# Turning y by transposing transfers in place of TensorE's transpositions, with one plain down product made in blocks

## The chip, the cores and the metric

The kernel runs on the 8 cores of one Trainium2 chip. Each core works on 4 of the 32 sequences and all run the same program, so no core waits for another. The metric is the device time of the slowest core, in microseconds (us).

## The reference, cut to what matters

Each sequence is 2048 tokens of 1024 features, and gets one macaron layer:

```python
x = x + 0.5 * ffn(layernorm(x))
x = x + attn(layernorm(x))
x = x + 0.5 * ffn(layernorm(x))

def ffn(x):                       # hidden size 3072, integer weights scaled by 1/127
    h = silu(x @ wg.T) * (x @ wu.T)
    return h @ wd.T

def attn(x):
    q = x @ Wq.T;  v = x @ Wv.T   # 16 heads of 64
    state = ema_scan(sigmoid(beta), v)          # along the tokens
    y = q * state
    y = (y - mean(y)) * rsqrt(var(y) + eps) * gamma + beta_ln    # over the features
    y = y * silu(x @ Wg.T)
    return y @ Wo.T
```

## The kernel before, in words

A sequence is worked in two units u of 1024 tokens. For each sequence s the engines go through the same list of stages: `ffn(s, 0)` and `ffn(s, 1)` (the first feed-forward of unit 0 and 1), then the attention layer as `vq(s, 0)`, `gates(s, 0)`, `vq(s, 1)`, `wo(s, 0)`, `gates(s, 1)`, `wo(s, 1)`, then `ffn(s, 2)` and `ffn(s, 3)`. A feed-forward f = 4s + k has two halves hs of the hidden size.

The order of the work on TensorE is a written list, `GROUPS`. One group fills one of the 8 PSUM banks; `bank_table` gives each group the bank that has been out of use longest, and TensorE waits in `bank_free` until the reader of the group that had it before is through. So TensorE can run up to 8 groups ahead of VectorE or ScalarE.

**The attention layer.** v, q and the gate come from TensorE with features on the partitions (`project`, L861), 8 matmuls of 512 columns a group, for 8 blocks m of 128 features and two halves g of 512 tokens. VectorE scans v along the tokens and multiplies by q into `Y[u]`, features x tokens (L1758, L1766; `y_out` counts). The normalisation of y is over the features, so y is turned:

- `y_to_tokens` (TensorE, L839): for each chunk c of 128 tokens eight transpositions of 128x128 fill one bank (group "yt"). They stand between the gate groups (unit 0) or the output products (unit 1), where `to_tokens` puts them.
- `y_sums` (ScalarE, L1234, L1239): reads that bank twice, once to copy it to `YT[u]` with its sum over the features, once for the sum of squares.
- `norm_y(s, u, h)` (VectorE, L1376 to L1384): for four chunks, mean and variance from the sums, a reciprocal root by small steps (`rstd`), then one subtract-and-multiply for each chunk (`yn_set`).
- `y_to_features` (TensorE, L852): eight transpositions into one bank (group "yb"), for half h of the tokens and two blocks m; `to_features` puts these groups behind certain m of `vq(s, 1)` (unit 0) or `gates(s, 1)` (unit 1).
- `affine` (ScalarE, L1218): from that bank to `Y[u]` with gamma and beta. Then `gate_y` (VectorE, L1745) multiplies by silu of the gate, and `wo` (TensorE, L1058) makes the output product; it needs half 0 of the tokens to start, and half 1 from c = 4 on.

ScalarE also makes silu of the gate in `gates` (L1254), and issues the loads of weights into the ring `RNG` (`refill`). Each engine takes its instructions in written order.

**SyncE's queue** moves the normalised x of the next stages through DRAM and back for the turn to features (`put`, `fetch` in `exchange_step`; xb<-XSM, XSM<-xb), and VectorE finishes that turn by blocks of 32x32 (L1369). In the first sequence it also stores weights that GpSimd loaded with a cast (`save`, `save_down`).

**The down product** is plain (`plain_down`, L913: 16 groups of 12 matmuls) or made of seven products of blocks (`strassen_down`, L951: 28 groups of 6 matmuls), which need sums of blocks of the weights (`sum_down`, L1412, in `WD`) and of h (`sum_h`, L1526 to L1530, in `R`). `is_plain_down` names the plain ones: feed-forward 0 in both halves, and half 1 of feed-forward 1. `down_casts` loads the integer weights for these (GpSimd, L612), and the sums made in the meantime are stored for all later feed-forwards.

Buffers that matter here: `Y[0]` lies in `H`, `YT[0]` in `R`, `Y[1]` and `YT[1]` in `WD`, the gate in `R`.

Of the kernel before, what the change touches and what calls it, by code (L numbers as in the profile page):

```python
# [48 lines left out]
def is_plain_down(f, hs):  # L49

    return (f, hs) in ((0, 0), (0, 1), (1, 1))
# [73 lines left out]
def to_features(u, m):  # L125

    at = {1: (0, 0), 2: (0, 2), 3: (1, 0), 4: (1, 2)} if u == 0 else {
        1: (0, 0), 2: (0, 2), 4: (1, 0), 5: (1, 2)}
    return [(at[m][0], at[m][1] + j) for j in range(2)] if m in at else []


def vq_groups(s, u):
    for m in range(KC):
        for kind in ("v", "q"):
            for g in range(2):
                yield (kind, s, u, m, g)
        if u == 1:
            for h, i in to_features(0, m):
                yield ("yb", s, 0, h, i)


def g_groups(s, u):
    for m in range(KC):
        for g in range(2):
            yield ("g", s, u, m, g)
        if u == 0:
            for c in to_tokens(m):
                yield ("yt", s, 0, c, 0)
        else:
            for h, i in to_features(1, m):  # L150
                yield ("yb", s, 1, h, i)
# [9 lines left out]
def wo_groups(s, u):  # L161
    for c, n in wo_order(u):
        yield ("wo", s, u, c, n)
        if u == 0 and n:
            for cy in to_tokens(c):
                yield ("yt", s, 1, cy, 0)
# [19 lines left out]
def bank_table():  # L186
# [4 lines left out]
    for no, (kind, f, hs, m, j) in enumerate(GROUPS):  # L191
# [3 lines left out]
        else:  # L195
            b = min((q for q in range(8) if q not in live), key=lambda q: last[q])
            before.append(last[b] if last[b] >= 0 else None)
            if kind in ("prod", "dprod"):
                chain[(kind, f, hs, m, j)] = b
                if j == 1:  # L200
                    assert GROUPS[last[b]][0] not in ("turn", "yt", "yb")
# [213 lines left out]
def build_program():  # L415
# [87 lines left out]

    psum_full = sem("psum_full")
# [160 lines left out]
    def _(sp):  # L665
# [41 lines left out]

        def save(*name):
# [18 lines left out]

        def save_down(j):

            sp.wait_ge(wd_summed, 10 if j in (4, 5) else 8)  # L730
            sp.dma_start(out=wd_bf[1][:, 3 * D * j:3 * D * (j + 1)], in_=d_block(j)).then_inc(wd_saved[j], 16)

        for s in range(SEQS):
# [18 lines left out]
            for m in range(KC):  # L752
                if s == 0:
                    save("vq", 0, 0, m)
                    if m < 5:
                        save_down((0, 1, 2, 3, 6)[m])
                if m in (2, 4):
                    exchange_step(6 * s + 3, m // 2 - 1)
            if s == 0:
                save_down(4)  # L760
                save_down(5)
                for i in range(4):
                    save("g", 0, 0, i)
                for i in range(4):
                    save("wo", 0, 0, i)
            exchange(6 * s + 4)
# [6 lines left out]
    def _(t):  # L773
        def bank_free(no):
# [24 lines left out]
            elif kind == "yt":  # L799
                t.wait_ge(ysum_set, ((a * 2 + b) * NC + i) * 2 + 2)  # L800
            elif kind == "yb":
                t.wait_ge(aff_out, y2_no(a, b, i, 2 * j + 1))
# [20 lines left out]
        def turn_first(c):  # L823
# [7 lines left out]
            mm.then_inc(psum_full, 1)  # L831

        def y_to_tokens(s, u, c):
            group = ("yt", s, u, c, 0)
            out = bank(*group).bitcast(BF16)
            t.wait_ge(y_out, att_no(s, u, KC - 1, c // 4))
            bank_free(GROUP_NO[group])
            for m in range(KC):
                mm = t.transpose(out[:, 128 * m:128 * (m + 1)],  # L839
                                 Y[u][:, T * m + 128 * c:T * m + 128 * (c + 1)], IDN[:])  # L840
            mm.then_inc(psum_full, 1)

        def y_to_features(s, u, h, i):
            group = ("yb", s, u, h, i)
            out = bank(*group).bitcast(BF16)
            t.wait_ge(yn_set, (s * 2 + u) * NC + 4 * h + 4)
            bank_free(GROUP_NO[group])
            for m in (2 * i, 2 * i + 1):
                for c in range(4):
                    o = 512 * (m % 2) + 128 * c  # L850
                    f = D * (4 * h + c) + 128 * m
                    mm = t.transpose(out[:, o:o + 128], YT[u][:, f:f + 128], IDN[:])  # L852
# [103 lines left out]
        def strassen_down(f, hs):  # L956
            if (f, hs) == (1, 0):
                t.wait_ge(wd_summed, 5)
# [59 lines left out]
        def vq(s, u):  # L1018
            for m in range(KC):
# [7 lines left out]
                if u == 1:  # L1027
                    for h, i in to_features(0, m):
                        y_to_features(s, 0, h, i)

        def gates(s, u):
            for m in range(KC):
# [5 lines left out]
                if u == 0:  # L1038
                    for c in to_tokens(m):
                        y_to_tokens(s, 0, c)  # L1040
                else:
                    for h, i in to_features(1, m):
                        y_to_features(s, 1, h, i)

        def wo(s, u):
            p0 = ITEM_NO[("wo", s, u, 0)]
            for c, n in wo_order(u):
# [14 lines left out]
                if u == 0 and n:  # L1062
                    for cy in to_tokens(c):
                        y_to_tokens(s, 1, cy)
# [16 lines left out]
    def _(a):  # L1081
# [29 lines left out]
        def save_down(j):  # L1111

            a.wait_ge(wd_summed, 5)
            a.dma_start(out=wd_bf[0][:, 3 * D * j:3 * D * (j + 1)], in_=d_block(j)).then_inc(wd_saved[j], 16)
# [7 lines left out]
        def plain_tiles(f, hs):  # L1122
            for m, g in tile_order(f, hs):
# [13 lines left out]
                elif (f, hs) == (1, 0) and m < 7:  # L1137
                    save_down(m)
# [61 lines left out]
        def ffn(s, k):  # L1200
            f = 4 * s + k
            for hs in range(2):
# [4 lines left out]
                if not is_plain_down(f, hs):  # L1207
                    for c in range(4):
                        copy_down_p5(f, hs, c)
                        if (f, hs) == (1, 0):  # L1210
                            load(ITEM_NO[("t", 1, 1, c)])

        def affine(s, u, h, i):
            group = ("yb", s, u, h, i)
            a.wait_ge(psum_full, full(*group))
            for m in (2 * i, 2 * i + 1):
                o = 512 * (m % 2)
                a.activation(Y[u][:, T * m + 512 * h:T * m + 512 * (h + 1)],  # L1218
                             bank(*group).bitcast(BF16)[:, o:o + 512], AF.Identity,
                             scale=GAM[:, m:m + 1], bias=BET[:, m:m + 1]).then_inc(aff_out, 1)  # L1220

        def y_sums(s, u, c):

            group = ("yt", s, u, c, 0)
            src = bank(*group).bitcast(BF16)
            a.wait_ge(psum_full, full(*group))
# [653 lines left out]
```

## Time and profile before

| what | value |
|---|---|
| median of 3 runs | 4561.53 us (4558.19 to 4832.4) |
| the profiled execution: its own time | 4563.72 us |
| its span on the slowest core (core 4) | 4562.2 us |
| spans of all cores | 4546.9 to 4562.2 us |
| TensorE busy, share of the span | 98% |
| VectorE, ScalarE, GpSimd busy | 71%, 27%, 2% |
| mean granted TensorE clock, all cores | 0.997 to 0.998 of full |

The page and the trace show one execution on the slowest core. PE is TensorE, DVE VectorE, ACT ScalarE, POOL GpSimd, SP SyncE; L839 is line 839 of the kernel. A duration is that of one instruction; matmuls overlap, so what one costs in the stream is read from the distance of starts. In a table of windows each row has its stretch (us from the span's start), its length, then busy us and count for PE, PE's weight loads, DVE, ACT and POOL, then the granted clock (1.00 is full), the DMA engines' mean busy share and GB/s. A DMA queue's row has its packets, MB and share of 16 engines' span; q10 is ScalarE's queue of weight loads, q1 SyncE's, with some stores of ScalarE's.

### The profile page before, as it was taken

Reading aid. Unit: us, or ns where it says so; the run is one execution under the profiler, and the core shown is the slowest. Engines: PE = TensorE matmul, PEld = TensorE weight load, DVE = VectorE, ACT = ScalarE, POOL = GpSimd, SP = SyncE. Lnnn points to the kernel's source line nnn. Section 1 sums busy time; section 2 is a strip of 40 time slices with the busy share of each in tenths; the row PEclk is TensorE's granted clock in tenths of the full one; section 3 lists DMA queues with packets and bytes.
Section 4 is the critical chain, followed back from the end, with each engine's and each line's share of the span. In section 5 each row is a group of like instructions: output and inputs, shape, how many; then the busy total and the mean of one; then the engine's idle time right before and its main releaser. Section 6 shows DMA issues by size and latency. Waiting matters only on the chain.

```text
span 4562.2 us, 70347 instructions; the slowest of 8 cores (4546.9 to 4562.2 us)
## 1 busy us (share of the span) xinstructions
PE 4475.2 (98%) x21099; PEld 2052.8 (45%) x21528; DVE 3225.4 (71%) x5581; ACT 1243.1 (27%) x2103; POOL 87.8 (2%) x138
## 2 busy tenths in 40 slices
PE   7999999999999999999999999999999999999999
PEld 3444444444444444444444444544444444444444
DVE  3456657777778775777777866677777777667765
ACT  2001133222222203322222221432222222232222
POOL 1000000000000000000000000000000000000000
PEclk9999999999999999999999999999999999999999
DMA  9677563576765641557675543255656554334554
GB/s 137 140 187 199 129 183 122 171 217 188 218 191 168 192 128 61 172 180 222 189 214 190 175 160 102 76 196 183 201 183 201 183 178 149 114 100 164 193 172 150
DMA packets 263085, 761.73 MB, mean 167 GB/s; under 512 B 21824, under 2 KB 116032, under 8 KB 262720
## 3 DMA queue, kind: packets, MB, share of 16 engines
q10 hardware_dynamic: 95472, 537.70, 35.3%
q1 hardware_dynamic: 135920, 132.46, 9.9%
q0 software_dynamic: 31328, 87.04, 9.7%
q8 instruction: 188, 3.08, 0.3%
q14 instruction: 177, 1.45, 0.1%
HBM read 687.39 MB, written 123.21 MB: 178 GB/s over the span
## 4 chain that ended last, share of the span: by engine, by line
PE 94%; DMA 3%; issue 1%; DVE 1%; ACT 0%; SPq 0%; ACTq 0%; DVEq 0%; POOL 0%; POOLq 0%
PE BANK L904 45%; PE BANK L951 22%; PE BANK L861 14%; PE BANK L1058 5%; PE BANK L874 4%; PE BANK L913 3%; DMA RNG<-wgu 1%; PE BANK L852 1%; PE BANK L839 1%; DMA RNG<-wgu_b 0%; DMA wgu_b<-RNG 0%; DMA xb<-XSM 0%; DMA XSM<-xb 0%; DMA X<-x 0%; DVE BN L1311 0%
## 5 line engine op out<-in xcount | busy, mean ns | idle before, releaser
L904 PE MATMUL BANK<-XN,RNG 128*128 128x512 bf16 x5463 | 1311.3, 379 | 8.3 <-DMA RNG<-wgu_b 1.4
L904 PE MATMUL BANK<-R,RNG 128*128 128x512 bf16 x4092 | 1010.5, 379 | 7.0
L904 PEld LDWEIGHTS BANK<-XN,RNG 128*128 128x128 bf16 x5568 | 542.4, 98 | 667.2 <-issue 17.8
L861 PE MATMUL BANK<-XN,RNG 128*128 128x512 bf16 x2996 | 668.8, 379 | 7.3 <-ACT R L1254 3.0
L951 PE MATMUL BANK<-WD,H 128*128 128x512 bf16 x2728 | 630.3, 379 | 3.8 <-DVE H L1528 0.4
L904 PEld LDWEIGHTS BANK<-R,RNG 128*128 128x128 bf16 x4176 | 404.4, 98 | 508.2 <-issue 29.0
L951 PE MATMUL BANK<-WD,R 128*128 128x512 bf16 x2039 | 480.7, 379 | 4.6 <-DVE R L1656 1.6
L861 PEld LDWEIGHTS BANK<-XN,RNG 128*128 128x128 bf16 x3072 | 297.7, 98 | 351.0 <-issue 3.7
L1149 ACT ACTIVATE R<-BANK 128x512 f32<-128x512 f32 x348 | 207.8, 597 | 836.1 <-PE BANK L904 835.7
L951 PEld LDWEIGHTS BANK<-WD,H 128*128 128x128 bf16 x2784 | 269.7, 98 | 333.5 <-issue 14.5
L1588 DVE TENSOR_TENSOR BANK<-BANK,R 128x512 f32<-128x512 f32 x348 | 242.6, 697 | 166.0 <-PE BANK L904 159.9
L1598 DVE TENSOR_TENSOR R<-R,BANK 128x512 f32<-128x512 f32 x348 | 238.6, 686 | 169.1 <-PE BANK L904 101.8
L1603 DVE TENSOR_TENSOR H<-SG,BANK 128x512 bf16<-128x512 bf16 x348 | 236.1, 678 | 168.0 <-ACT SG L1173 167.3
L1156 ACT ACTIVATE SG<-BANK 128x512 bf16<-128x512 f32 x348 | 207.8, 597 | 398.1 <-PE BANK L904 393.3
L951 PEld LDWEIGHTS BANK<-WD,R 128*128 128x128 bf16 x2088 | 203.6, 98 | 250.1 <-issue 8.5
L1173 ACT ACTIVATE SG<-BANK 128x512 bf16<-128x512 f32 x348 | 207.8, 597 | 397.5 <-PE BANK L904 396.2
L874 PE MATMUL BANK<-XN,RNG 128*128 128x512 bf16 x1129 | 254.2, 384 | 22.9 <-DMA RNG<-wgu 20.1
L1611 DVE TENSOR_TENSOR H<-SG,R 128x512 bf16<-128x512 bf16 x348 | 241.1, 693 | 38.1 <-DVE R L1607 2.3
L1166 ACT ACTIVATE R<-BANK 128x512 f32<-128x512 f32 x348 | 207.8, 597 | 169.1 <-PE BANK L904 169.1
L1311 DVE BATCH_NORM_STATS2 BN<-X 128x6 f32<-128x512 bf16 x384 | 238.7, 680 | 9.7 <-DMA X<-x 9.2
L1607 DVE TENSOR_TENSOR R<-BANK,R 128x512 f32<-128x512 f32 x348 | 237.8, 683 | 0.0
L1198 ACT ACTIVATE R<-BANK 128x512 f32<-128x512 f32 x116 | 69.3, 597 | 522.5 <-PE BANK L951 493.6
(98 smaller groups left out, 3203.5 us busy)
## 6 DMA issues: line engine op xcount, KB each, us to landing
RNG<-wgu_b ACTq DMA_DIRECT2D x348, 896.0 KB, 6.4
WD<-wd_b ACTq DMA_DIRECT2D x196, 768.0 KB, 8.4
xb<-XSM SPq DMA_DIRECT2D x76, 512.0 KB, 3.7
XSM<-xb SPq DMA_DIRECT2D x304, 128.0 KB, 5.5
o<-X POOLq DMA_DIRECT2D x30, 1024.0 KB, 7.7
RNG<-wvq_b ACTq DMA_DIRECT2D x56, 512.0 KB, 3.4
RNG<-wgu POOLq DMA_DIRECT2D x36, 512.0 KB, 12.6
X<-x POOLq DMA_DIRECT2D x28, 512.0 KB, 11.5
```

What stands on the lines that cost most here:

```text
L861: mm = t.matmul(out, w[:, 128 * k:128 * (k + 1)], XN[u][:, T * k + 512 * g:T * k + 512 * (g + 1)], start=(k == 0), stop=(k == KC - 1))
L874: mm = t.matmul(out, w[:, 128 * (k % 4):128 * (k % 4 + 1)], XN[u][:, T * k + 512 * g:T * k + 512 * (g + 1)], start=(k == 0), stop=(k == KC ...
L904: mm = t.matmul(out, w[:, 128 * k:128 * (k + 1)], x, start=(k == 0 and j in FIRST), stop=(k == 3), skip_group_check=(j not in FIRST))
L951: mm = t.matmul(bank(*group), h, d_block(D_BLOCK[j])[:, 512 * i:512 * (i + 1)], start=(i == 0 and j in FIRST), stop=(i == 5), skip_group_c ...
L1058: mm = t.matmul(out, Y[u][:, T * k + 128 * c:T * k + 128 * (c + 1)], w[:, 512 * (k % 4):512 * (k % 4 + 1)], start=(k == 0), stop=(k == KC ...
L1149: a.activation(P5, bank("prod", f, hs, m, 5), AF.Copy).then_inc(copy_out, 1)
L1311: ins = v.bn_stats(BN[:, 12 * c + 6 * j:12 * c + 6 * j + 6], X[u][:, D * c + 512 * j:D * c + 512 * (j + 1)])
L1588: v.tensor_tensor(bank("prod", f, hs, m, 1), bank("prod", f, hs, m, 4), P5, ALU.subtract).then_inc(e_out, 1)
L1598: v.tensor_tensor(Z, CP, bank("prod", f, hs, m, 2), ALU.subtract).then_inc(z_out, 1)
L1603: v.tensor_tensor(H[:, h_col(m, 0):h_col(m, 0) + 512], SG[:, 512 * (n % 2):512 * (n % 2 + 1)], bank("prod", f, hs, m, 2), ALU.mult).then_i ...
L1607: v.tensor_tensor(Z, bank("prod", f, hs, m, 6), Z, ALU.add).then_inc(c22_out, 1)
L1611: v.tensor_tensor(H[:, h_col(m, 1):h_col(m, 1) + 512], SG[:, o:o + 512], Z, ALU.mult).then_inc(h_out, 1)
```

## The change

y is turned by DMA. For each block m, as soon as its y is there, SyncE issues one transposing transfer of 128x1024 from `Y[u]` to the token layout in `YT[u]`; after the normalisation one for each chunk c back. ScalarE's sums read `YT[u]` in SBUF and write their unused output to `SG`, each waiting for the one before; the affine step works in place in `Y[u]`. `norm_y` for unit 1 is one call for all eight chunks. `to_features` for unit 1 puts the affine steps behind m = 2, 3, 6, 7. `is_plain_down` keeps feed-forward 0 alone, so (1, 1) goes through `sum_h` and `strassen_down`; its five weight sums are made in the tiles of (1, 1), at m = 6, 8, 9, 10 and 11, and ScalarE stores the seven blocks in place of SyncE.

```diff
 def is_plain_down(f, hs):
-    return (f, hs) in ((0, 0), (0, 1), (1, 1))
+    return f == 0
@@ to_features
     at = {1: (0, 0), 2: (0, 2), 3: (1, 0), 4: (1, 2)} if u == 0 else {
-        1: (0, 0), 2: (0, 2), 4: (1, 0), 5: (1, 2)}
+        2: (0, 0), 3: (0, 2), 6: (1, 0), 7: (1, 2)}
@@ SyncE
+        def y_to_tokens(s, u, m):
+            sp.wait_ge(y_out, att_no(s, u, m, 1))
+            if s == 0 and u and m == 0:
+                for j in range(2, 6):
+                    sp.wait_ge(wd_saved[j], 32)
+            sp.dma_start(out=YT[u].rearrange("p (c d) -> p c d", d=D)[:, :, 128 * m:128 * (m + 1)],
+                         in_=Y[u][:, T * m:T * (m + 1)], transpose=True).then_inc(yt_in, 16)
+        def y_to_features(s, u, h):
+            for c in range(4 * h, 4 * h + 4):
+                sp.wait_ge(yn_set, (s * 2 + u) * NC + c + 1)
+                sp.dma_start(out=Y[u].rearrange("p (m t) -> p m t", t=T)[:, :, 128 * c:128 * (c + 1)],
+                             in_=YT[u][:, D * c:D * (c + 1)], transpose=True).then_inc(yb_in[h], 16)
-        def save_down(j):
...
             for m in range(KC):
                 if s == 0:
                     save("vq", 0, 0, m)
-                    if m < 5:
-                        save_down((0, 1, 2, 3, 6)[m])
                 if m in (2, 4):
                     exchange_step(6 * s + 3, m // 2 - 1)
+                y_to_tokens(s, 0, m)
             if s == 0:
-                save_down(4)
-                save_down(5)
                 for i in range(4):
                     save("g", 0, 0, i)
+            for h in range(2):
+                y_to_features(s, 0, h)
+            for m in range(KC):
+                y_to_tokens(s, 1, m)
+            if s == 0:
                 for i in range(4):
                     save("wo", 0, 0, i)
+            for h in range(2):
+                y_to_features(s, 1, h)
             exchange(6 * s + 4)
@@ TensorE: y_to_tokens, y_to_features, their calls and their groups "yt" and "yb" go
@@ ScalarE
                         if (f, hs) == (1, 0):
                             load(ITEM_NO[("t", 1, 1, c)])
+                        elif f == 1:
+                            for j in ((0, 1), (2, 3), (4, 5), (6,))[c]:
+                                save_down(1, j)
@@ affine
-            a.wait_ge(psum_full, full(*group))
+            a.wait_ge(yb_in[h], 64 * (s * 2 + u + 1))
...
+                y = Y[u][:, T * m + 512 * h:T * m + 512 * (h + 1)]
+                a.activation(y, y, AF.Identity,
                              scale=GAM[:, m:m + 1], bias=BET[:, m:m + 1]).then_inc(aff_out, 1)
@@ y_sums
+            src = YT[u][:, D * c:D * (c + 1)]
             if c == 0:
+                a.wait_ge(yt_in, 128 * (s * 2 + u + 1))
...
+            if no:
+                a.wait_ge(ysum_set, no - 1)
+            a.activation(SG[:, 0:D], src, AF.Identity,
                          accum_out=YSUM[:, c:c + 1]).then_inc(ysum_set, 1)
+            if no:
+                a.wait_ge(ysum_set, no)
+            a.activation(SG[:, D:2 * D], src, AF.Square,
@@ VectorE, between_tiles
+            elif (s, k, hs) == (0, 1, 1) and m in (6, 8, 9, 10, 11):
+                sum_down(1, (6, 8, 9, 10, 11).index(m))
@@ attention
-            if s == 0:
-                sum_down(1, 3)
-                sum_down(1, 4)
             for h in range(2):
-                norm_y(s, 0, h)
+                norm_y(s, 0, 4 * h, 4)
...
                 if c == 5:
-                    norm_y(s, 1, 0)
+                    norm_y(s, 1, 0, NC)
             v.wait_ge(wo_add, wo_no(s, 0, NC - 1, 1))
             moments(0, (NC - 1,))
-            norm_y(s, 1, 1)
             norm_step(6 * s + 4, 0, 0)
             gate_y(s, 1, 0)
             norm_step(6 * s + 4, 0, 1)
-            norm_step(6 * s + 4, 0, 2)
             gate_y(s, 1, 1)
             for i, (c, n) in enumerate(wo_order(1)):
                 wo_sum(s, 1, c, n)
-                if i in (1, 3, 5):
-                    norm_step(6 * s + 4, 0, 3 + i // 2)
-                if i == 7:
+                if i in (1, 3, 5, 7):
+                    norm_step(6 * s + 4, 0, 2 + i // 2)
+                if i == 9:
```

## Rows read from the trace of the kernel before

**Rows 1.** The page: busy time of each engine, and the chain that ended last, by engine

```profile
PE 4475.2 (98%) x21099; PEld 2052.8 (45%) x21528; DVE 3225.4 (71%) x5581; ACT 1243.1 (27%) x2103; POOL 87.8 (2%) x138
...
PE 94%; DMA 3%; issue 1%; DVE 1%; ACT 0%; SPq 0%; ACTq 0%; DVEq 0%; POOL 0%; POOLq 0%
```

**Rows 2.** Windows: busy time by stage; the first in sequence 1, the rest in sequence 2

```profile
422.15:496.50 74.35, 73.01 (x332) 32.51 (x337) 43.34 (x60) 28.61 (x48) 4.78 (x9) 1.00 0.75 178
1655.50:1710.80 55.30, 55.04 (x253) 25.06 (x257) 47.29 (x74) 0.00 (x0) 0.00 (x0) 1.00 0.57 172
1710.80:1742.00 31.20, 30.99 (x190) 16.11 (x193) 7.53 (x23) 21.06 (x41) 0.00 (x0) 1.00 0.21 69
1742.00:1800.80 58.80, 58.48 (x317) 28.60 (x321) 36.90 (x58) 15.10 (x24) 0.00 (x0) 1.00 0.22 72
1800.80:1832.00 31.20, 30.99 (x189) 16.09 (x192) 22.96 (x56) 12.88 (x25) 0.00 (x0) 1.00 0.05 18
...
1863.20:1890.90 27.70, 27.59 (x128) 12.57 (x129) 27.60 (x36) 0.60 (x1) 0.00 (x0) 1.00 0.36 110
```

**Rows 3.** Groups by line: the transpositions on TensorE; columns busy us, mean ns, idle before

```profile
L839 PE MATMUL BANK<-IDN,WD 128*128 128x128 bf16 x256 | 18.9, 219 | 0.0
...
L852 PE MATMUL BANK<-IDN,R 128*128 128x128 bf16 x256 | 17.1, 219 | 0.8 <-DVE H L1758 0.8
```

**Rows 4.** Timeline of TensorE in the second sequence's attention layer: start us, length us

```profile
1717.70 0.61 PE L839 MATMUL BANK<-IDN,H 128*128 128x128 bf16 x8
1718.14 3.62 PE L861 MATMUL BANK<-XN,RNG 128*128 128x512 bf16 x16
...
1800.82 7.07 PE L1058 MATMUL BANK<-RNG,H 128*128 128x512 bf16 x31
```

**Rows 5.** Groups by line: VectorE's sums of weight blocks and of blocks of h

```profile
L1526 DVE TENSOR_TENSOR R<-H 128x1024 bf16<-128x1024 bf16 x174 | 120.4, 692 | 18.6 <-DVE H L1611 1.4
...
L1528 DVE TENSOR_TENSOR H<-H 128x512 bf16<-128x512 bf16 x174 | 74.0, 425 | 18.1
...
L1412 DVE TENSOR_TENSOR WD<-WD 128x3072 bf16<-128x3072 bf16 x10 | 17.4, 1744 | 0.0
```

**Rows 6.** Timeline of GpSimd: the last casting load for the plain down product

```profile
426.35 0.53 POOL L612 DMA_DIRECT2D WD<-wdown  x1 [0.39 <-issue]
```

**Rows 7.** The tile WD on GpSimd: time to landing of its loads

```profile
DMA to landing us min/median/max: 9.1/19.2/28.4
```

**Rows 8.** The page: DMA queues, and issues with KB each and us to landing

```profile
q10 hardware_dynamic: 95472, 537.70, 35.3%
q1 hardware_dynamic: 135920, 132.46, 9.9%
...
xb<-XSM SPq DMA_DIRECT2D x76, 512.0 KB, 3.7
XSM<-xb SPq DMA_DIRECT2D x304, 128.0 KB, 5.5
```

**Rows 9.** Timeline of VectorE: last y product, and two normalisations of y

```profile
1750.19 1.92 DVE L1384 TENSOR_SCALAR R<-R,MVY,RSY 128x1024 bf16<-128x1024 bf16 x4
...
1801.09 0.69 DVE L1766 TENSOR_TENSOR WD<-H,BANK 128x512 bf16<-128x512 f32 x1 [1.04 <-PE BANK L861]
...
1825.71 0.15 DVE L1376 TENSOR_SCALAR MVY<-YSUM 128x4 f32<-128x4 f32 x1
...
1829.80 1.92 DVE L1384 TENSOR_SCALAR WD<-WD,MVY,RSY 128x1024 bf16<-128x1024 bf16 x4
```

**Rows 10.** Timeline of ScalarE: two of y's sums, and four affine steps

```profile
1742.85 1.02 ACT L1239 ACTIVATE SG<-BANK 128x1024 bf16<-128x1024 bf16 x1
...
1743.84 1.03 ACT L1234 ACTIVATE R<-BANK 128x1024 bf16<-128x1024 bf16 x1
...
1839.68 2.78 ACT L1218 ACTIVATE WD<-BANK,BET,GAM 128x512 bf16<-128x512 bf16 x4
```

**Rows 11.** Timeline of TensorE in the first sequence's g0, a wait

```profile
616.55 3.89 PE L861 MATMUL BANK<-XN,RNG 128*128 128x512 bf16 x15 [3.01 <-ACT R L1254]
```

More of the change, by code:

```diff
@@ L145, in g_groups @@
             yield ("g", s, u, m, g)
[L146 to L151, printed above, removed]
 def wo_order(u):
@@ L163, in wo_groups @@
         yield ("wo", s, u, c, n)
-        if u == 0 and n:
-            for cy in to_tokens(c):
-                yield ("yt", s, 1, cy, 0)
 def all_groups():
@@ L200, in bank_table @@
                 if j == 1:
-                    assert GROUPS[last[b]][0] not in ("turn", "yt", "yb")
+                    assert GROUPS[last[b]][0] != "turn"
         if kind in ("prod", "dprod"):
@@ L502, in build_program @@
     xm_in = [sem(f"xm_in{i}") for i in range(2)]
+    yt_in = sem("yt_in")
+    yb_in = [sem(f"yb_in{h}") for h in range(2)]
     psum_full = sem("psum_full")
@@ L830, in turn_first @@
                                  XF[:, D * c + 128 * k:D * c + 128 * (k + 1)], IDN[:])
[L831 to L852, printed above, removed]
             mm.then_inc(psum_full, 1)
@@ L1061, in wo @@
                 mm.then_inc(psum_full, 1)
-                if u == 0 and n:
-                    for cy in to_tokens(c):
-                        y_to_tokens(s, 1, cy)
         t.wait_ge(idn_in, 16)
@@ L1230, in y_sums @@
                     a.wait_ge(yn_set, (s * 2 + u) * NC)
-                if s == 0 and u:
-                    for j in range(2, 6):
-                        a.wait_ge(wd_saved[j], 32)
-            a.activation(YT[u][:, D * c:D * (c + 1)], src, AF.Identity,
+            if no:
+                a.wait_ge(ysum_set, no - 1)
+            a.activation(SG[:, 0:D], src, AF.Identity,
                          accum_out=YSUM[:, c:c + 1]).then_inc(ysum_set, 1)
-            no = ((s * 2 + u) * NC + c) * 2
-            if no >= 3:
-                a.wait_ge(ysum_set, no - 2)
-            a.activation(SG[:, D * (c % 2):D * (c % 2 + 1)], src, AF.Square,
+            if no:
+                a.wait_ge(ysum_set, no)
+            a.activation(SG[:, D:2 * D], src, AF.Square,
                          accum_out=YSUM[:, NC + c:NC + c + 1]).then_inc(ysum_set, 1)
@@ L1371, in turn_pair, with norm_y @@
                             "p (n k b) -> p n k b", k=KC, b=32)).then_inc(xn_set, 1)
-        def norm_y(s, u, h):
-            v.wait_ge(ysum_set, (s * 2 + u) * 2 * NC + 8 * h + 8)
-            mv = MVY[:].rearrange("p (c two) -> p c two", two=2)[:, 4 * h:4 * h + 4, :]
-            step(v.tensor_scalar(mv[:, :, 0], YSUM[:, 4 * h:4 * h + 4], 1.0 / D, None, ALU.mult))
+        def norm_y(s, u, c0, n):
+            v.wait_ge(ysum_set, (s * 2 + u) * 2 * NC + 2 * (c0 + n))
+            mv = MVY[:].rearrange("p (c two) -> p c two", two=2)[:, c0:c0 + n, :]
+            step(v.tensor_scalar(mv[:, :, 0], YSUM[:, c0:c0 + n], 1.0 / D, None, ALU.mult))
             after_step()
-            step(v.tensor_tensor(RT[:, 0:4], mv[:, :, 0], mv[:, :, 0], ALU.mult))
+            step(v.tensor_tensor(RT[:, 0:n], mv[:, :, 0], mv[:, :, 0], ALU.mult))
             after_step()
-            step(v.scalar_tensor_tensor(mv[:, :, 1], YSUM[:, NC + 4 * h:NC + 4 * h + 4], 1.0 / D,
-                                        RT[:, 0:4], ALU.mult, ALU.subtract))
-            rstd(MVY, RSY, 4 * h, 4)
-            for c in range(4 * h, 4 * h + 4):
+            step(v.scalar_tensor_tensor(mv[:, :, 1], YSUM[:, NC + c0:NC + c0 + n], 1.0 / D,
+                                        RT[:, 0:n], ALU.mult, ALU.subtract))
+            rstd(MVY, RSY, c0, n)
+            for c in range(c0, c0 + n):
                 v.tensor_scalar(chunk(YT[u], c), chunk(YT[u], c), MVY[:, 2 * c:2 * c + 1],
@@ L1409, in sum_down @@
             if i >= 3:
-                v.wait_ge(psum_full, full("down", hs, hs, NC - 1, 1))
+                if hs == 0:
+                    v.wait_ge(psum_full, full("down", 0, 0, NC - 1, 1))
                 v.wait_ge(wd_summed, 5 * hs + i - 1)
@@ L1706, in plain_down @@
                     continue
[L1707 to L1708 removed]
+                if 1 <= c <= 5:
+                    sum_down(0, c - 1)
                 if c in (2, 3):
[L1710 removed]
+                    done_moments(0, 0, (c - 2,))
                 elif c in (5, 6):
[L1712 removed]
+                    done_moments(0, 0, (c - 1,))
         def sum_x(f, l, u, i):
```

42 lines of the change are left out of this document (7 added, 35 removed).

## The prediction

> **What bounds the kernel now.** I read the page first, then TensorE's groups, its timeline through one attention layer, the busy time by stage, and last the DMA queues, because the change takes work from TensorE and gives it to a queue. The page shows TensorE busy for 98% of the span and holding 94% of the chain that ended last [rows 1]. In the stages of the second sequence's attention layer it is busy in all but 0.1 to 0.3 us of each stage, at granted clock 1.00, the higher of its two levels, 2.4 GHz [rows 2]. So whatever leaves TensorE's stream comes off the time one for one, and whatever makes it wait is added one for one. I call the stages q0 (L861 for v and q, unit 0), g0 (gate), q1, o0 (output product), g1 and o1; [rows 2] has a line for each but g1, which is as long as g0.
>
> **Term 1: the transpositions leave TensorE.** L839 and L852 have 4 groups of 256 records, 1,024 in all [rows 3], which is 4 sequences x 2 units x (8 to tokens + 8 to features) groups of 8. Their listed 219 ns each is not what they cost, as they overlap. The timeline has eight of them starting at 1717.70 and the next products at 1718.14 [rows 4]: eight cost 0.44 us, 0.056 us each. The stages say the same: g0 takes 31.2 us with 64 transpositions, and o1, with 128 products as g0 has and no transposition, 27.7 [rows 2]. The difference, 3.5 us for 64, is 0.055 each. 1,024 x 0.056 = 57 us less.
>
> **Term 2: the last plain down product becomes products of blocks.** For (1, 1), 16 groups of 12 matmuls (192) become 28 groups of 6 (168). o1 has 128 in 27.7 us, 0.216 us each [rows 2]. 24 x 0.216 = 5 us less. It happens once, in the first sequence. What it adds lies on VectorE: sum_h for six blocks, at 0.69 + 0.43 + 0.42 + 0.42 us, 11.8 us, and five sums of weight blocks at 1.74 us, 8.7 us, which move ahead of the product [rows 5]. In that stage VectorE is busy 43 of 74 us [rows 2], so 20 more fit. The sums need the four casting loads, of which the last was issued at 426.35 [rows 6]; no load of that group took over 28.4 us [rows 7], so they are in by 455; the first sum comes at m = 6, 6 x 6.2 us after the stage's start at 422, that is 459. I take nothing, and keep a loss of up to 5 us for loads that come later. The seven stores of weights go from SyncE's queue to ScalarE's, behind copies for which nothing waits long.
>
> **Term 3: the wait for the transfers.** The change adds 128 transposing transfers of 256 KB to SyncE's queue (16 for each unit). No row shows one. Call T the time from one to the next when they are queued. The bounds: the weight queue q10 moves 537.70 MB in 35.3% of the span, 334 MB per ms, or 0.8 us for 256 KB. SyncE's own queue takes 9.9% of the span on 16 engines for 135,920 packets [rows 8], 53 ns a packet. A transposed 256 KB falls into 1,024 rows of 256 B, 64 for each DMA engine, so 3.4 us; and if it costs per byte what that queue's smallest transfers cost (128 KB in 5.5 us, to landing [rows 8]), 11 us. I take 3.4 us, as these are also short pieces that cross partitions, and keep 0.8 and 11. One transfer alone I give 4 us to landing, from xb<-XSM's 3.7 [rows 8].
>
> Where does T count? Times are from the start S of o0, whose matmuls now take 27.6 us. The last y product lies 1.0 us behind S (1801.09 + 0.69 against 1800.82) [rows 4, 9], so the last transfer lands at S + 5. ScalarE's 16 sums then take 1.0 us each (1742.85, 1743.84) [rows 10], and about 0.1 more as each now waits for the one before: S + 22.6. VectorE comes to norm_y after c = 5, at S + 23; its small steps take 4.1 us (1825.71 to 1829.80) and its chunks 0.48 each [rows 9], so the first normalised chunk is there at S + 27.6 and the last at S + 31. Then eight transfers back, all in by S + 30 + 8T. Behind them ScalarE has four affine steps (2.8 us [rows 10]), a silu (0.6) and VectorE a gate product (0.4) before o1 may start: S + 33.9 + 8T. TensorE is through g1 at S + 55.2. So **nothing is lost up to T = 2.7 us, and 8 us per us of T beyond it, in each of four sequences.** SyncE's wait for the normalised chunks holds back only the exchange of x, whose first norm comes later anyway. With T = 3.4 this is 6 us x 4 = 24 us.
>
> Three other places have room at T = 3.4. On the way to tokens in q1, the queue first has four transfers of unit 0 left (from about 12 us into q1: VectorE's second norm had its chunks at 1750.19, 8 us into q1 [rows 9], and q1 now starts 3.5 us earlier), then eight; the last may land 8.2 us into o0 before VectorE's norm_y, which eight free banks cover to S + 34.5, stops TensorE. That is 12T against 49 us: T = 4.1. In q0 eight transfers have 53 us: T = 6.6. VectorE's one long norm_y (8 us where two took 6 each) is covered by the same banks with 3 us to spare. In g0 ScalarE has 3.2 us of work per m (two silus of 0.6 and two of those sums) where TensorE now has 3.45 and had 3.9; the added waits bring it to 3.4 to 3.6, so I count nothing and keep 5 us over the run.
>
> In the first sequence SyncE also stores the cast weights of v and q. Already TensorE idles 3.0 us ahead of 616.55, behind a silu of ScalarE [rows 11], which in that order has to load them again once they are stored. Now the last two stores stand behind y products, but the block stores have left the queue. Between nothing and 13 us (two steps of m at 6.9); I take 3.
>
> **The sum.** -57 - 5 + 24 + 3 = -35 us against the profiled execution's 4563.7 (span 4562.2), or 4529; the median of the runs is 2.2 us less, so **4527 us**. If SyncE's queue is as fast as the weights', it is 4502.
>
> Two statements of the Trainium skill pull T apart. "DMA: Bandwidth & Descriptors", section Latency and other measured facts, has a transposing DMA at 261 GB/s, an estimate of 1.0 us for 256 KB; by it the sum is 4502. "VectorE: DVE Perf Modes", section The three transpose paths, puts a 128x128 block by DMA at 1309 ns beside 390 on TensorE and advises TensorE "if PSUM dest is OK"; eight such blocks make an estimate of 10.5 us, by which the sum is near 5185. No row here shows such a transfer; What TensorE's blocks cost in this stream, 0.056 us each [rows 4], is far under that page's 390 ns.
>
> **The rivals.** *Fully hidden:* T is at most 2.7 us and terms 1 and 2 are all there is, with 3 us of sequence 1: 4502. For it speaks q10's rate; against it that this queue's packets are short. *The queue decides (other side):* SyncE's queue carries a chain, tokens, sums, norm, features, twice for each sequence, and TensorE waits at its end. With T = 6.9, one transfer for each m of the q stages, g1 loses 8 x 4.2 = 34 us, q1 to o0 12 x 2.8 = 34, q0 2: 70 for each sequence, 280 - 59 = +221, or 4783. It is slower than before from a cost of 15 us a sequence, T = 4.5, and by over 2% from T = 5.4 (22 + 16 = 38 us, net +91). For it speaks 5.5 us for only 128 KB; against it, that four of those run side by side. *The queue is the bound all along:* T = 11, twice 5.5, gives 66 + 83 + 35 = 184 us a sequence, 738 - 59 = +679, 5240. For it speaks only the landing time; against it the 53 ns a packet. *The order in sequence 1 only:* the stores stand longer behind y, at most 13 + 5 us on top of any case; no case by itself.
>
> **How the numbers follow.** Forecast (T 2.7 to 5.4, 4502 to 4652) 0.32; fully hidden 0.24; queue decides (T 5.4 to 8.5) 0.27; bound all along 0.13; a gain that I don't see 0.04. The forecast's own range is 4495 to 4650. For 8 in 10 the low end goes to 4490, under the hidden case, and the high end to T = 8, (42 + 47 + 11) x 4 - 59 = +341, some 4900. Faster by over 2% (91 us) is beyond what leaves TensorE, 0.02; slower by over 2% takes the two slow cases and a little, 0.41; within 2%, about what a measurement of this kernel can tell from no change, 0.57.
>
> **What would show it.** Right: no L839 or L852 rows, g0, g1 and o0 at 27.6 us each and q1 at 55.2; 24 matmuls fewer; in the table of DMA issues YT<-Y and Y<-YT with times to landing near 4 us; TensorE idle before o1 by some 6 us, released from an activation at the affine line. Wrong: landing times of over 8 us and TensorE idle in o0 and g1 by tens of us behind ScalarE's silu or the output sums; or a queued exchange of x (XSM<-xb) whose landing grows, with VectorE's turns waiting in q0.

## The result, and the profile after

The changed kernel takes 0.9976 of the time of the one before (95% interval 0.9967 to 0.9985): 11 us less of 4562, where 35 us less were forecast. The time, 4551 us, lies within the forecast's range and is within 2% of no change, but the gain is a third of the one forecast. The profiled execution took 4551.4 us, with a span of 4549.9 on its slowest core.

The page of the changed kernel, busy time and the chain by engine, then from its table of DMA queues and issues (columns as in [rows 1, 8]; a transposing issue has no KB):

```profile
PE 4428.3 (97%) x20071; PEld 1995.9 (44%) x20480; DVE 3232.9 (71%) x5557; ACT 1248.6 (27%) x2107; POOL 87.8 (2%) x138
...
PE 89%; DMA 5%; DVE 2%; issue 2%; SPq 1%; ACT 1%; ACTq 0%; DVEq 0%; POOL 0%; POOLq 0%
```

```profile
q1 hardware_dynamic: 270080, 160.53, 14.9%
...
WD<-WD SPq DMA_TRANSPOSE x64, 4.9
R<-H SPq DMA_TRANSPOSE x32, 5.4
H<-R SPq DMA_TRANSPOSE x32, 3.4
```

TensorE's listed work fell as it had to, but it holds 89% of the chain where it held 94%: DMA, VectorE and SyncE's queue have come in. The windows of the second sequence's attention layer (columns as in [rows 2]; q0, g0, q1, o0, then g1 and the start of o1 in pieces) show where:

```profile
1647.70:1703.00 55.30, 55.04 (x253) 25.05 (x256) 45.43 (x72) 0.00 (x0) 0.00 (x0) 1.00 0.71 187
1703.00:1730.60 27.60, 27.49 (x127) 12.51 (x128) 9.39 (x25) 20.61 (x39) 0.00 (x0) 1.00 0.60 132
1730.60:1785.90 55.30, 54.98 (x252) 25.06 (x257) 36.71 (x58) 16.45 (x26) 0.00 (x0) 1.00 0.71 143
1785.90:1813.50 27.60, 27.50 (x127) 12.54 (x128) 20.82 (x52) 16.73 (x32) 0.00 (x0) 1.00 0.11 29
1813.50:1842.20 28.70, 27.75 (x126) 12.34 (x127) 15.65 (x41) 10.58 (x18) 0.00 (x0) 1.00 0.99 168
1842.20:1851.60 9.40, 0.06 (x1) 0.00 (x0) 1.90 (x5) 6.62 (x13) 0.00 (x0) 0.74 0.94 232
1851.60:1860.00 8.40, 8.35 (x27) 3.27 (x28) 6.12 (x13) 2.57 (x4) 0.00 (x0) 0.68 0.63 156
```

q0, g0, q1 and o0 have the lengths worked out ahead, 55.3, 27.6, 55.3 and 27.6 us: the transpositions' time is gone in full. All of this layer's loss is in the last three lines. The DMA engines are busy for 0.99 of g1, then TensorE stands for 9.4 us, and when it starts again its granted clock is 0.68, between the two levels of 1.2 and 2.4 GHz, after 1.00 before it stood.

TensorE's stage lengths from the starts in its timeline, in us, for each sequence (the whole layer without waits and transpositions would be 138.1 + 27.6 + 27.6 + 27.6 = 221):

| kernel, sequence | q0 + g0 + q1 | o0 | g1 | o1 | layer |
|---|---|---|---|---|---|
| before, 1 | 151.0 | 31.2 | 31.2 | 27.6 | 241.0 |
| before, 2, 3 and 4 each | 145.3 | 31.2 | 31.2 | 27.6 | 235.3 |
| after, 1 | 154.2 | 27.4 | 35.9 | 30.4 | 248.0 |
| after, 2 | 138.1 | 27.6 | 38.1 | 30.2 | 234.1 |
| after, 3 | 138.1 | 27.6 | 34.5 | 29.0 | 229.3 |
| after, 4 | 142.0 | 27.6 | 33.6 | 29.9 | 233.1 |

The four layers together take 944 us, and took 947. So 57 us of transpositions were given up and some 60 us of waiting and slow clock, where there had been 6, came in: 41 in g1 and o1 (11, 13, 8 and 8) and 16 at the start of the first sequence, 4 at that of the fourth.

The layers give only 2 of the 12 us between the two spans; the rest lies in the feed-forwards. The stretch ahead of the first q0 is 17 us shorter (537.9 and 520.9 us), but here two different cores are compared, and within one execution this stretch differs by up to 19 us from core to core; its mean over the eight cores is 531.5 before and 524.9 after. The feed-forwards between the layers and behind the last are together 7 us longer. What lengthens them was not taken apart.

The chain of g1 in the second sequence, from the timelines of the changed kernel, TensorE, VectorE's chunks, SyncE's queue and ScalarE (start us, us; ACTq is ScalarE's DMA issue):

```profile
1785.89 27.79 PE L1028 MATMUL BANK<-RNG,H 128*128 128x512 bf16 x126
1813.52 24.34 PE L840 MATMUL BANK<-XN,RNG 128*128 128x512 bf16 x110
...
1851.65 30.38 PE L1028 MATMUL BANK<-RNG,WD 128*128 128x512 bf16 x126 [9.39 <-DVE WD L1714]
```

```profile
1813.13 3.74 DVE L1350 TENSOR_SCALAR WD<-WD,MVY,RSY 128x1024 bf16<-128x1024 bf16 x8
```

```profile
1813.75 24.55 SPq L711 DMA_TRANSPOSE WD<-WD  x8
```

```profile
1815.58 0.38 ACTq L1067 DMA_DIRECT2D RNG<-wgt_b  x1
1816.04 2.65 ACTq L1067 DMA_DIRECT2D RNG<-wo_b  x3
...
1822.48 0.33 ACTq L1067 DMA_DIRECT2D RNG<-wo_b  x1
...
1835.09 2.93 ACT L1187 ACTIVATE WD<-WD,BET,GAM 128x512 bf16<-128x512 bf16 x4 [10.36 <-DMA WD<-WD]
...
1847.47 2.92 ACT L1187 ACTIVATE WD<-WD,BET,GAM 128x512 bf16<-128x512 bf16 x4 [2.78 <-DMA WD<-WD]
```

The chunks were ready from 1813.6 to 1816.9, but SyncE needed 24.55 us to issue the eight transfers. The fourth landed at 1835.0 and the last at 1847.4. ScalarE's affine steps waited for them (10.36 and 2.78 us), the last silus of the gate stood behind those steps in ScalarE's order, VectorE's gate product behind the silus, and TensorE behind the gate product. The second of these waits is an exception. In the other three sequences of this core ScalarE stood for the first four transfers alone, and TensorE's waits before o1 are shorter:

```profile
738.46 30.60 PE L1028 MATMUL BANK<-RNG,WD 128*128 128x512 bf16 x126 [6.50 <-DVE WD L1714]
...
2960.03 29.16 PE L1028 MATMUL BANK<-RNG,WD 128*128 128x512 bf16 x126 [6.50 <-DVE WD L1714]
...
4070.84 30.12 PE L1028 MATMUL BANK<-RNG,WD 128*128 128x512 bf16 x125 [5.77 <-DVE WD L1714]
```

In the middle lie five loads of weights of 512 KB, issued by ScalarE from 1815.6 to 1822.5. That they are the cause has to be shown, since a transfer whose source is new might also be slow by itself.

### The profile page after: what moved, and what is told of

The parts are those of the page before. It is cut to its first block, busy times and chain, and to the rows that moved or that the text cites. A ratio compares the mean times of both kernels' runs of the same rounds, so it can differ in the third digit from the quotient of the medians.

```text
span 4549.9 us, 68248 instructions; the slowest of 8 cores (4528.4 to 4549.9 us)
## 1 busy us (share of the span) xinstructions
PE 4428.3 (97%) x20071; PEld 1995.9 (44%) x20480; DVE 3232.9 (71%) x5557; ACT 1248.6 (27%) x2107; POOL 87.8 (2%) x138
## 4 chain that ended last, share of the span: by engine, by line
PE 89%; DMA 5%; DVE 2%; issue 2%; SPq 1%; ACT 1%; ACTq 0%; DVEq 0%; POOL 0%; POOLq 0%
PE BANK L883 45%; PE BANK L930 23%; PE BANK L840 11%; PE BANK L853 4%; PE BANK L1028 4%; PE BANK L892 2%; DMA RNG<-wgu 1%; DMA RNG<-wgu_b 1%; DMA xb<-XSM 1%; SPq L711 1%; DMA WD<-WD 1%; ACT WD L1187 0%; SPq L679 0%; DVE X L1753 0%; SPq L704 0%
## 5 line engine op out<-in xcount | busy, mean ns | idle before, releaser
L930 PE MATMUL BANK<-WD,H 128*128 128x512 bf16 x2826 | 653.3, 379 | 2.9
L930 PE MATMUL BANK<-WD,R 128*128 128x512 bf16 x2105 | 496.7, 379 | 4.1 <-DVE R L1625 0.8
L930 PEld LDWEIGHTS BANK<-WD,H 128*128 128x128 bf16 x2880 | 279.1, 98 | 344.0 <-issue 14.2
L1580 DVE TENSOR_TENSOR H<-SG,R 128x512 bf16<-128x512 bf16 x348 | 241.0, 693 | 37.8 <-DVE R L1576 1.8
```

The costliest lines, as they stand in the source:

```text
L930: mm = t.matmul(bank(*group), h, d_block(D_BLOCK[j])[:, 512 * i:512 * (i + 1)], start=(i == 0 and j in FIRST), stop=(i == 5), skip_group_c ...
L1580: v.tensor_tensor(H[:, h_col(m, 1):h_col(m, 1) + 512], SG[:, o:o + 512], Z, ALU.mult).then_inc(h_out, 1)
```

## The experiments

Each was timed against the kernel before. The theory was that ScalarE's weight loads slow the transfers in g1 and that this, not the norm or the transfers' own cost, is what the gain went into. The rival was a transfer of 3 us by itself. A second question was what the down product's part is worth.

**The down product alone** (`e_down`): the kernel before with the diff's edits of `is_plain_down`, `sum_down`, `between_tiles`, `strassen_down` and `save_down`, and nothing of y.

> The kernel before with only the (1, 1) down product made in blocks (its sums in the tiles, its stores on ScalarE). By 24 matmuls at 0.216 us: 5 us less, ratio 0.9989. Rival: the five weight sums and the stores cost as much as is won in the first sequence, ratio 1.000 or above.

Measured: 0.9975 (0.9964 to 0.9987), 11 us less, twice what the matmuls give. The windows of q0, g0 and q1 in the first sequence of this run show the rest: g0 is 31.2 us long and the three are 145.3, where the kernel before took 5.7 us more and idled 3.0 of them in g0 [rows 11].

```profile
531.30:586.60 55.30, 55.04 (x253) 25.07 (x257) 44.25 (x71) 0.00 (x0) 2.64 (x5) 1.00 0.66 157
586.60:617.80 31.20, 31.04 (x190) 16.12 (x193) 10.58 (x26) 21.02 (x41) 0.00 (x0) 1.00 0.54 196
617.80:676.60 58.80, 58.43 (x316) 28.56 (x321) 36.88 (x58) 15.09 (x24) 2.11 (x4) 1.00 0.42 108
```

In the kernel before, ScalarE stood at that point for a store of gate weights, and SyncE issued those four stores behind two of the down product's blocks; a line of ScalarE's timeline and two of SyncE's, before:

```profile
615.81 0.60 ACT L1254 ACTIVATE R<-BANK 128x512 bf16<-128x512 f32 x1 [7.35 <-DMA wgt_b<-RNG]
```

```profile
607.23 2.09 SPq L731 DMA_DIRECT2D wd_b<-WD  x2
609.41 4.09 SPq L712 DMA_DIRECT2D wgt_b<-RNG  x4
```

With the block stores moved, SyncE issues the stores of gate weights at 583.35, and TensorE idles nowhere from q0 to q1. Two sums of weight blocks left VectorE's part of the same stage with this edit; what they alone are worth was not tried.

**y's part alone** (`e_yonly`): the changed kernel with the down product of (1, 1) plain and its blocks stored from SyncE's queue again.

```diff
-    return f == 0
+    return (f, hs) in ((0, 0), (0, 1), (1, 1))
@@ SyncE, first sequence
                     save("vq", 0, 0, m)
+                    if m < 5:
+                        save_down((0, 1, 2, 3, 6)[m])
```

> The kernel before with only y's part of the change: transposing transfers, one-step normalisation, affine steps in place; the (1, 1) down product stays plain and its seven blocks are stored from SyncE's queue. The down part alone gave 0.9975 and the whole 0.9976. If the parts add up, y's part gives nothing: 1.000 (57 us won on TensorE, as much lost in waits). Rival: y's transfers and the seven stores on one queue hurt each other in the first sequence, which the moved stores cure: then it is above 1.001, and the down part is worth more inside the change than alone.

Measured: 1.0026 (1.0014 to 1.0038). By itself, the transfer of y's turn from TensorE to the queue costs 12 us. TensorE's timeline in the first sequence:

```profile
600.68 10.48 PE L849 MATMUL BANK<-XN,RNG 128*128 128x512 bf16 x40 [3.86 <-DVE H L1730]
617.65 9.02 PE L849 MATMUL BANK<-XN,RNG 128*128 128x512 bf16 x32 [6.49 <-ACT R L1226]
...
654.73 43.78 PE L849 MATMUL BANK<-XN,RNG 128*128 128x512 bf16 x192 [6.70 <-DVE H L1730]
```

q0 to q1 take 163.9 us here and 154.2 in the changed kernel. The parts don't add up (1.0026 and 0.9975 make 1.0001, the whole is 0.9976): 10 of those 11 us are this stage on the two slowest cores, and on average over the eight cores it takes 162.1 us here and 148.6 in the changed kernel. Here y's transfers and seven more stores of 768 KB meet on one queue. The rival of the expectation held in its number; that the stores do it, and not the two weight sums that VectorE also makes in this stage, is likely but not shown.

**Small weight loads in g1** (`e_small`): the loads that ScalarE issues at m = 0 and 2 of gates(s, 1) carry 256 columns of a row; part of the output and gate weights is left as it was in the ring.

```diff
+            n = 256 if small else dst.shape[-1]
-            a.dma_start(out=dst, in_=w_bf[kind][i]).then_inc(w_loaded[spot(p)], 16)
+            a.dma_start(out=dst[:, 0:n], in_=w_bf[kind][i][:, 0:n]).then_inc(w_loaded[spot(p)], 16)
```

> The changed kernel, where ScalarE's weight loads issued in the first four blocks m of gates(s, 1) carry 256 columns of each row only, so part of the output weights is stale. Theory: the eight transfers back in g1 are slow (24.6 us to issue in the second sequence) because these loads, issued at 1815.6 to 1822.5, share the DMA engines. Then here the eight are issued in 10 to 15 us, as in q1, TensorE no longer waits 9 us before o1, its clock stays up behind it, and some 41 us of the run go: ratio near 0.989. Rival: a transfer back takes 3 us by itself, as its source is just written chunk by chunk; then nothing changes, 0.9976.

Measured: 0.9897 (0.988 to 0.9913). SyncE's queue and TensorE in the second sequence:

```profile
1814.21 11.88 SPq L711 DMA_TRANSPOSE WD<-WD  x8
```

```profile
1843.08 27.79 PE L1028 MATMUL BANK<-RNG,WD 128*128 128x512 bf16 x128 [1.31 <-DVE WD L1716]
```

Eight transfers are issued in 11.88 us, not 24.55; TensorE waits 1.31 us, not 9.39; and o1's 128 matmuls take 27.8 us again, so the slow clock went with the wait. The transfer of 3 us by itself is ruled out.

**Late weight loads** (`e_late`): nothing left out; the loads of m = 0 (but the gate's own), 2 and 4 go behind the silu of m = 5.

```diff
+                        if u and m < 6:
+                            held += [p for p in due if ITEMS[p][0] != "g"]
+                            due = [p for p in due if ITEMS[p][0] == "g"]
...
+                    if u and m == 5 and g == 1:
+                        for p in held:
+                            load(p)
```

> The changed kernel with nothing left out: the loads of output weights (and the next feed-forward's) that ScalarE issues at m = 0, 2 and 4 of gates(s, 1) are issued behind the silu of m = 5. Theory as for the small loads: the transfers back go first and fast, the loads still land before o1 needs them (2.5 MB in about 10 us): ratio 0.989 to 0.991. Rival 1: transfers slow by themselves, 0.9976. Rival 2: the loads come too late and TensorE waits at o1 for RNG<-wo_b instead, 0.997 or above.

Measured: 0.9903 (0.9886 to 0.9919), 44 us less than before and the lowest ratio of a complete kernel here, though the interval of `e_early` below overlaps it. SyncE's queue, ScalarE's queue and TensorE in the second sequence:

```profile
1811.24 13.19 SPq L711 DMA_TRANSPOSE WD<-WD  x8
```

```profile
1832.05 2.50 ACTq L1067 DMA_DIRECT2D RNG<-wo_b  x4
```

```profile
1840.43 27.79 PE L1028 MATMUL BANK<-RNG,WD 128*128 128x512 bf16 x128 [1.65 <-DVE WD L1723]
```

In this sequence four loads of output weights are moved, 2 MB, and they go 14 to 18 us later in the stage. The same bytes then cost 1.65 us of waiting in place of 9.39.

**Unit 1 back by TensorE** (`e_hybrid`): `y_to_features` of unit 1 and its groups as before, behind m = 1, 2, 4 and 5; the rest as changed.

> The changed kernel with unit 1's way back to features made by TensorE as before (256 transpositions, 32 groups, 14 us) and behind m = 1, 2, 4, 5. It takes away the wait for transfers in g1 altogether. Theory: g1 and o1 lose 41 us of waiting and slow clock over the run and gain 14 of transpositions: 27 us less than the changed kernel, ratio 0.9917. Rival: the wait there comes from the one-step normalisation, and stays: 0.9976 + 14 us, 1.0007.

Measured: 0.9939 (0.9918 to 0.9959), between the two expectations, and nearer the theory. g1 is 31.2 us in all four sequences, its length in the kernel before, so the one-step norm by itself makes nobody wait there. From o1's start to the next stage it is still 28.1 to 29.6 us, as the next stage starts with waits for VectorE. The change had moved some of VectorE's steps for the next x later; that this is the reason was not tried:

```profile
1875.33 1.02 PE L898 MATMUL BANK<-XN,RNG 128*128 128x512 bf16 x4 [1.48 <-DVE XN L1717]
1879.71 1.02 PE L898 MATMUL BANK<-R,RNG 128*128 128x512 bf16 x4 [1.39 <-DVE BANK L1579]
```

**The norm in two halves** (`e_early`): behind c = 3 and c = 5.

```diff
-                if c == 5:
-                    norm_y(s, 1, 0, NC)
+                if c in (3, 5):
+                    norm_y(s, 1, 2 * c - 6, 4)
```

> The changed kernel with unit 1's normalisation in two halves, the first behind c = 3 and the second behind c = 5 of the output products, so that the first four transfers back go out about 7 us earlier, when the DMA engines are idle (share 0.11 in o0). Theory: the last transfer lands some 5 to 7 us earlier, TensorE's wait before o1 shrinks by that and its slow clock with it: 20 to 35 us less, ratio 0.990 to 0.993. Rival: the last four transfers still meet the weight loads at the start of g1 and land as late; under 5 us less, 0.997.

Measured: 0.9917 (0.9886 to 0.9948), as expected. In the profiled run TensorE waits 1.31 us before each o1, as with small loads. The transfers start 6.7 us ahead of g1 (which starts at 1831.71), and the first four take 1.2 to 1.9 us each to issue. The last four still meet the weight loads, at up to 5.2 us each, and nobody waits for them. SyncE's queue and TensorE:

```profile
1824.99 26.41 SPq L711 DMA_TRANSPOSE WD<-WD  x8
```

```profile
1860.82 27.79 PE L1028 MATMUL BANK<-RNG,WD 128*128 128x512 bf16 x128 [1.31 <-DVE WD L1714]
```

So the one-step norm is part of the loss as well: not by its length, but as it sends all eight transfers, and so the four for which ScalarE stands first, into the stage in which the weights come.

**Both cures** (`e_late_early`): the two edits together.

> The changed kernel with both cures of the wait in g1: output weights loaded late (0.9903 alone) and unit 1's normalisation in two halves (0.9917 alone). Theory: both remove the same wait, of which 1.3 to 1.7 us for each sequence is left with either; together nothing is added but that rest, 0.989 to 0.991. Rival: they remove different waits and add up, 0.985 or below.

Measured: 0.9936 (0.9915 to 0.9957). They don't add up; together they are no better than the late loads alone, and may be a little worse (the two intervals just touch). g1 is 29.1 to 29.3 us, but the next feed-forward starts with 4.94, 1.59 and 1.39 us of waits for VectorE in sequences 1 and 2. Whether the second normalisation's small steps on VectorE are what delays its work there was not tried.

**The stores of sequence 1 ahead of y** (`e_saves`, and on top of the late loads `e_late_saves`, of both cures `e_late_early_saves`):

```diff
+                if s == 0 and m == 4:
+                    for i in (5, 6, 7):
+                        save("vq", 0, 0, i)
                 y_to_tokens(s, 0, m)
```

> The changed kernel; in the first sequence SyncE issues the last three stores of v and q weights right behind the exchange at m = 4, ahead of y's transfers 4 to 7. Theory: TensorE idled 6.5 us at 599 behind a silu, as ScalarE waited for a store issued at 585 behind transposing transfers, which landed 12.7 us later, and 4.4 us at 632 as a consequence. Most of that goes: 5 to 10 us, ratio 0.996. Rival: the idle time moves to y's sums, which then wait for the transfers: 0.9976.

Measured: 0.9971 (0.9957 to 0.9986), not to be told from 0.9976; the rival of the expectation held. In the changed kernel a silu waited for a store; here y's sums wait for y's transfers, and TensorE for the silus behind them. A line each of ScalarE's and TensorE's timelines in the changed kernel:

```profile
598.47 1.57 ACT L1220 ACTIVATE R<-BANK 128x512 bf16<-128x512 f32 x3 [10.26 <-DMA wvq_b<-RNG]
```

```profile
599.21 28.53 PE L840 MATMUL BANK<-XN,RNG 128*128 128x512 bf16 x117 [6.52 <-ACT R L1220]
```

The same two timelines of this kernel:

```profile
610.27 1.06 ACT L1204 ACTIVATE SG<-R 128x1024 bf16<-128x1024 bf16 x1 [13.18 <-DMA R<-H]
```

```profile
613.08 23.44 PE L843 MATMUL BANK<-XN,RNG 128*128 128x512 bf16 x96 [8.50 <-ACT R L1223]
```

> The changed kernel with the late weight loads (0.9903 alone) and the stores of the first sequence ahead of y. If the two waits are separate, the gains add: 5 to 10 us below the late loads alone, ratio 0.988 to 0.989. Rival: the first sequence's idle time was already gone or only moves: 0.9903.

Measured: 0.9936 (0.9873 to 0.9998), too wide to tell either from the other.

> As the run before, with the first sequence's last three stores ahead of y's transfers 4 to 7. The stores alone gave 0.9971 against 0.9976, and the idle time moved from the silu to y's sums. Theory: the first sequence has more bytes to move than its stage has room for, in whatever order, so nothing is gained here either: the same ratio as without. Rival: with the late loads the order matters, 3 to 8 us less.

Measured: 0.9924 (0.9902 to 0.9947) against 0.9936 (0.9915 to 0.9957) without the stores: no difference that these intervals show. Which bytes of the first sequence are the ones too many was not taken apart.

## Why the prediction was wrong, point by point

The terms of the sum and what the two profiled executions show, as means over their eight cores (4554.8 us before, 4541.0 after), in us:

| term | forecast | measured |
|---|---|---|
| transpositions off TensorE | -57 | -57 |
| stretch ahead of the first q0 (down product) | -5 | -7 |
| waits in q0 to q1, first sequence | +3 | +6 |
| waits and slow clock in g1 and o1 | +24 | +40 |
| other feed-forwards | 0 | +4 |
| sum | -35 | -14 |

**Term 1 (57 us off TensorE)** held: q0, g0, q1 and o0 have the lengths forecast.

**Term 2 (5 us)** was right for the matmuls and mis-sized as a whole: alone it gives 11 us. The prediction counted the seven stores' move from SyncE's queue as nothing. The step that failed here is the first sequence's: I had the 3.0 us of idle time at 616.55 in view as a thing that could get worse, and didn't ask whether the stores' move would cure it. In the kernel before with the down part alone, q0 to q1 are 145.3 us, 5.7 less than on the slowest core before and 4.7 less than its cores' mean.

**The chain in unit 1** held up to the transfers back. With S = 1785.9 the first sum starts at S + 4.5 (forecast 5) and the first normalised chunk is there at S + 27.7 (27.6). Behind the transfers the path is another than the one forecast. The prediction let o1 wait for the last of the eight, with 3.9 us of work behind it. In the trace ScalarE stands at the first affine step, behind m = 2, until the fourth transfer has landed, and in its written order twelve affine steps and ten silus follow before o1 may start: 13.7 us from that step to o1, on every core and in every sequence but two. Of these 32 stretches of g1, the last transfer held ScalarE up in two (2.8 us in the one shown above, 0.1 in the other); in the rest it had landed 4 to 10 us before o1 started.

The bound, nothing lost if the last transfer lands by about S + 51, is not borne out either. With small loads every transfer has landed 14 to 16 us before o1, and 1.31 us of waiting are left each time. Nothing of ScalarE waits for a transfer there; four affine steps, which the change put behind m = 6, stand ahead of the last two silus. Two lines of ScalarE's timeline in `e_small`, where TensorE is through g1 at 1841.8 and starts o1 at 1843.08:

```profile
1838.90 2.92 ACT L1188 ACTIVATE WD<-WD,BET,GAM 128x512 bf16<-128x512 bf16 x4
1841.72 1.06 ACT L1221 ACTIVATE R<-BANK 128x512 bf16<-128x512 f32 x2
```

The prediction put this order's cost at nothing; it is 5 us over the four sequences. In `e_hybrid`, with these steps behind m = 4 and 5 as before, there is no wait before o1.

**Term 3's size (24 us)** is the step of the sum that failed most: 41 us came in g1 and o1 of this core. Idle time before the four o1 is 28.2 of them, near the 24 forecast, but by luck, as it came on another path. The first fault is that T was taken as one number of the queue. It isn't one. The transfers' own issue takes 1.23 us when nothing else is under way; the tile WD on SyncE's queue, L704 on the way to tokens, L711 back (ns: least, median, most):

```profile
L704 SPq DMA_TRANSPOSE WD<-WD x32: 1231/1233/1443, 637.8 to 4010.7; - x32
L711 SPq DMA_TRANSPOSE WD<-WD x32: 1232/1800/8266, 703.0 to 4058.7; - x32
...
DMA to landing us min/median/max: 3.1/4.9/18.2
```

In g1 of the second sequence it is 3.1 us on average (24.55 for eight): the first two take 1.2 and 1.3 us, the fourth and fifth, with the weight loads under way, 6.6 and 6.0. So the fourth, on which ScalarE waits, landed at S + 49.1; with T = 3.4 the prediction's own count has it at S + 44. My 3.4 us from 53 ns a packet lay near the average by luck, as it came from a queue in other stages; what I had not looked for is what else is issued in the stage in which the eight wait, though ScalarE's loads at that place stand in the trace of before. The second part that was missing is the clock, at nothing in the sum: 126 matmuls of o1 take 30.38 us where they took 27.79, 2.6 us on top of the 9.4 us of idle time, and 9 us over the four sequences. The third is 3 us of shorter stops inside g1, where TensorE waits for a bank behind the silus that stand behind the affine steps. I gave 2 us from the last issue to its landing; that was 1.9 to 5.3 us in 31 of the 32, and 9 in the one shown (1838.3 to 1847.4).

**The first sequence (3 us)** was undersized too: q0 to q1 are 154.2 us long, 16 over their matmuls, where the kernel before had 5.7 over. That is 10 more, within the bounds of 0 and 13 that I gave, but the value was taken from their low end. This core has the longest such stretch of the eight; on their mean it is 6 more (10.5 over the matmuls, and 4.9 before).

**The three places with room** mostly had it: no wait in q0, g0, q1 or o0 of sequences 2 and 3. In the fourth 4 us came on this core alone: 2.0 are a wait for VectorE, and the granted clock was 0.83 over the 10 us behind it.

**The rivals.** The fully hidden case (4502) is what `e_small` and `e_late` come near to, at 4515 and 4518 as their ratios of 4562. "The queue decides" has TensorE waiting at the end of SyncE's chain, which is what came, but it priced 70 us a sequence and waits in q1 and o0; 8 to 13 us came, all in g1 and o1. Its break-even is mis-added: at T = 4.5 its own terms give 14 + 5 = 19 us a sequence, and 15 us are reached at T = 4.3. The Trainium skill's "DMA: Bandwidth & Descriptors", section Latency and other measured facts, has a transposing DMA at 261 GB/s. Here 256 KB in 1.23 us of issue are 213 GB/s for one transfer with nothing else under way, and eight in a row in 11.88 us are 177; this is lower, and the measurement decides. The Trainium skill's "VectorE: DVE Perf Modes", section The three transpose paths, puts one 128x128 block at 1309 ns by DMA. Here a transfer of eight blocks takes 1233 ns to issue and, in a row, 1.5 us each, so for a run of blocks in one transfer the measurement decides against multiplying that figure by eight. (The advice for TensorE that the prediction quotes beside it stands in that page's section Rules for kernel authors.)

## What to carry to other kernels

A transfer that takes over an engine's work is not priced by one duration: list what else is issued in the very stage in which someone waits for it, and ask whether that could go later. Here four weight loads in each sequence, moved 14 to 18 us later, were worth 33 us, three times what the change itself gave. Ask too which of several transfers an engine stands for first, and how much of its written work is queued behind that wait: the fourth transfer counted here, not the last. When parts of a change move DMA issues between queues, time the parts alone, as their effects needn't add up.

## What the runs showed of the hardware

- A transposing transfer of 256 KB, SBUF to SBUF, took 1.23 us to issue on SyncE's queue and 3.1 us to landing at the least. It is heavy for the engines all the same. In `e_yonly`, whose queue has the same stores as before and the 128 transfers on top, the queue's share is 15.5% of the span where it was 9.9%: some 257 us of all 16 engines, or 2.0 us each, other traffic's hindrance included. Eight in a row kept them at 0.95 and 180 GB/s in `e_small`, almost without weight loads beside them; the queue of weight loads moves 334 MB per ms while it is busy [rows 8]:

```profile
1814.00:1826.10 12.10, 12.10 (x58) 5.49 (x57) 10.99 (x27) 4.49 (x8) 0.00 (x0) 1.00 0.95 180
```

- With five loads of 512 KB beside them, the same eight took twice the time to issue (24.55 and 11.88 us), and single issues up to 8.3 us. What stands behind them on the issuing queue starts late too: the exchange of x followed 25 us behind the start of g1, and 15 us in `e_small`.
- After 9.4 us without matmuls TensorE's granted clock was 0.68 over the next 8.4 us, and that idle stretch cost 2.6 us more than itself; those of 6.50, 6.50 and 5.77 us cost 2.8, 1.4 and 2.3. After 1.3 us of idle time o1 took 27.8 us at a granted clock of 1.00.
